# A new order of TensorE's products in attention and the first expert batch, with the other engines' orders kept

**Trace summary.** How to read it: one execution, slowest core, us unless ns; L and a number is a source line. 1 busy time by engine, 2 the same in 40 slices (tenths; PEclk the granted TensorE clock), 3 DMA queues, 4 the chain that set the end, 5 groups by cost and what they waited for, 6 DMA issues and landing times.

```text
span 178.9 us, 3632 instructions
## 1 busy us (share of the span) xinstructions
PE 152.5 (85%) x1188; PEld 128.9 (72%) x1188; DVE 132.2 (74%) x499; ACT 113.4 (63%) x269; POOL 46.7 (26%) x47
## 2 busy tenths in 40 slices
PE   6999797895499964999789999999999899969920
PEld 5787666673298642999578887979997899869920
DVE  7579889028955999328968876958999945896793
ACT  3787683834977565555496679944689376746803
POOL 5511003202001260002200220259552098202211
PEclk9999999889999999579999999999999999999995
DMA  5990630000000000000000000000000100100101
GB/s 170 314 330 12 146 94 2 4 0 0 0 0 4 0 4 0 0 0 0 5 2 0 4 0 4 0 0 2 4 0 2 59 4 0 57 4 0 52 11 59
DMA packets 10626, 6.01 MB, mean 34 GB/s; under 512 B 753, under 2 KB 10609, under 8 KB 10609
## 3 DMA queue, kind: packets, MB, share of 16 engines
q1 hardware_dynamic: 10192, 5.58, 11.1%
q10 hardware_dynamic: 416, 0.21, 0.4%
HBM read 3.69 MB, written 1.05 MB: 26 GB/s over the span
## 4 chain that ended last, share of the span: by engine, by line
PE 62%; DVE 26%; ACT 4%; issue 4%; POOL 1%; POOLq 0%; ACTq 0%; DVEq 0%
PE bank L681 15%; PE bank L486 7%; DVE negm L1208 6%; PE bank L355 5%; PE bank L356 4%; PE bank L357 4%; PE bank L352 4%; PE bank L463 3%; DVE Kb L1185 3%; PE bank L503 3%; PE bank L536 2%; DVE ST L1116 2%; DVE X L1364 2%; DVE Kb L1157 1%; PE bank L411 1%
## 5 line engine op out<-in xcount | busy, mean ns | idle before, releaser
L299 POOL TENSOR_TENSOR RS<-VE,nhalf 128x4 f32<-128x4 f32 x14 | 14.1, 1009 | 90.1 <-DVE VE L1124 90.1
L1208 DVE TENSOR_REDUCE negm<-bank 128x8 f32<-128x512 f32 x32 | 20.6, 684 | 13.9 <-PE bank L463 13.8
L1364 DVE SCALAR_TENSOR_TENSOR X<-bank,CW,X 128x128 f32<-128x128 f32 x80 | 22.5, 342 | 7.8 <-PE bank L681 7.7
L681 PEld LDWEIGHTS bank<-w2n,Pr 128*128 128x128 f32 x192 | 25.0, 191 | 2.0
L897 ACT ACTIVATE Pr<-bank 128x512 f32<-128x512 f32 x32 | 18.0, 598 | 12.4 <-PE bank L486 12.1
L681 PE MATMUL bank<-w2n,Pr 128*128 128x128 f32 x192 | 25.2, 275 | 0.0
L1019 ACT ACTIVATE Pr<-bank 128x512 f32<-128x512 f32 x27 | 16.3, 604 | 11.9 <-PE bank L357 11.8
L486 PE MATMUL bank<-Qs,Kb 128*128 128x128 f32 x128 | 19.7, 296 | 0.4 <-ACT Qs L837 0.2
L486 PEld LDWEIGHTS bank<-Qs,Kb 128*128 128x128 f32 x128 | 17.8, 208 | 2.0 <-issue 0.9
L355 PE MATMUL bank<-XH,w1h 128*128 128x512 f32 x32 | 15.2, 474 | 0.0
L315 POOL TENSOR_TENSOR Tm<-Tm 128x512 f32<-128x512 f32 x7 | 9.0, 1285 | 20.2 <-ACT Tm L1034 20.2
(11 more groups left out here) (158 smaller groups left out, 351.8 us busy)
## 6 DMA issues: line engine op xcount, KB each, us to landing
X<-in_L_attn_x SPq DMA_DIRECT2D x4, 256.0 KB, 4.0
Kb<-kone SPq DMA_DIRECT2D x8, 128.0 KB, 2.7
XP<-in_x_snake SPq DMA_DIRECT2D x3, 256.0 KB, 4.0
out<-XN SPq DMA_DIRECT2D x3, 256.0 KB, 2.2
w1n<-in_L_ffn_w SPq DMA_DIRECT2D x1, 512.0 KB, 4.8
w2n<-in_L_ffn_w SPq DMA_DIRECT2D x1, 512.0 KB, 5.9
out<-XN SPq DMA_DIRECT2D x2, 128.0 KB, 1.8
wqkv_n<-in_L_attn_w_qkv SPq DMA_DIRECT2D x1, 192.0 KB, 3.4
```

The lines of the kernel that those rows point to most:

```text
L681: i = mm(ps[output_bank(n, s)][:, s * P:(s + 1) * P], lhs[:, s * P:(s + 1) * P], w, start=True, stop=True)
L1208: V.tensor_reduce(negm[:, b % 2, s, 8 * half:8 * half + 8], bank(S1[n % 2], 8, KEYS), AX.X, ALU.max, negate=True).then_inc(S["mx"], 1)
L1364: V.scalar_tensor_tensor(out=acc[:, b, t], in0=ps[output_bank(n)][:, t * P:(t + 1) * P], scalar=CW[:, b, t, k:k + 1], in1=acc[:, b, t], op ...
```

**Starting point.**

| | before |
|---|---|
| median of 3 runs | 180.92 us (180.89 to 183.22) |
| the profiled execution's own time | 180.77 us |
| its span, first to last instruction | 178.9 us |
| mean granted clock of TensorE | 0.958 |
| busy: PE, DVE, ACT, POOL | 152.5, 132.2, 113.4, 46.7 us |

**Reference program.**

```
x = x + _layernorm(_L0_attn_ref(_layernorm(x), w_qkv, w_out))
x = x + _layernorm(_L0_ffn_ref(_layernorm(x), router_w, w1, w2, gate_up, down, gate_w))

# attention: qkv = x @ w_qkv.T; rows permuted; per batch, head and segment:
scores = einsum('bhsqd,bhskd->bhsqk', qh * scale, kd)      # kd: every second key
o = einsum('bhsqk,bhskd->bhsqd', softmax(scores), vd)      # then @ w_out.T
# experts:
probs = softmax(xf @ router_w); topw, topi = top_k(probs, 2)
h = silu(einsum('nd,edf->nef', xf, w1)); ye = einsum('nef,efd->ned', h, w2)
routed = einsum('ne,ned->nd', combine, ye)
shared = sigmoid(xf @ gate_w) * ((silu(gate) * up) @ down)
```

**Change tried.** Only the order of PE's calls changes, up to the last expert product of batch 0. The loop over the passes is written out, and the calls are put into a finer interleave: `scores_q` and `scores_k` are issued in single halves with other products between them, and `qkv` becomes two calls, `q_project` and `k_project`, that may stand apart. The two warm-up groups ahead of `max_T(0)` and one near the start move by a few places. The waits on the expert weights, which stood in front of `max_T(3)`, move to the first product that reads each of them. The loop over batches 1 to 3 after `project(3)` stays as it was.

The lists of ACT, DVE, POOL and SP are written out as well, but their instructions come in the same order as before. On DVE, three chained steps of the router used one shared counter and now signal a semaphore each; the number of waits is the same. `add_rows` (before: `residual2`) waits in addition for the signal of the `neg_mean` just ahead of it on DVE, once per batch. DVE's own wait on the constants' load is gone, since what it waits for besides comes later.

```diff
-            def qkv(b):
+            def q_project(b):
+
                 pe.wait_ge(S["xT"], b + 2)
                 pe.wait_ge(*((S["ks"], 2) if b == 1 else (S["vb"], 2 * b)))
                 mm(PBk[:], wqkv_n[:, 0], xT[:], start=True, stop=True).then_inc(S["qc"], 1)
+
+            def k_project(b):
+
+                pe.wait_ge(S["xT"], b + 2)
                 mm(PA[:, 0:KB], wqkv_n[:, 1], xT[:, 0:T:2], start=True, stop=True).then_inc(S["kc"], 1)
...
-            for n_ in ("w1hs", "w1ls", "guhs", "guls"):
-                pe.wait_ge(S[n_], 1)
-            pe.wait_ge(S["ld_w2"], 16)
-            pe.wait_ge(S["ld_dwn"], 16)
-            max_T(i)
...
+            scores_q(1, 2, (0,))
+            attend_T(0, 0)
+            attend(0, 1)
+            x_T(2)
+            scores_q(1, 2, (1,))
+            scores_q(1, 3, (0,))
...
-            def residual2(b):
-                neg_mean(1, b)
+                dve.wait_ge(nm[1], b + 1)
                 dve.wait_ge(ld_x[b], 16)
...
-                link(V.tensor_reduce(nmx[:, b, 1], EX[:, b, :, 0:E], AX.X, ALU.add))
-                dve.wait_ge(S["sm"], b + 1)
+                V.tensor_reduce(nmx[:, b, 1], EX[:, b, :, 0:E], AX.X, ALU.add).then_inc(S["sm"], 1)
...
+                dve.wait_ge(S["sm"], 2 * (b + 1))
```

More of the change, by code:

```diff
@@ new lines, in _ @@
+            scores_q(1, 1)
+            attend(0, 0)
+            values(1)
+            scores_q(1, 2, (0,))
[4 more added lines that the diff above has]
+            scores_q(1, 3, (0,))
+            scores_k(0, 2, (1,))
+            k_project(2)
+            scores_k(0, 3)
+            q_project(2)
+            attend(0, 2)
+            attend_T(0, 1)
+            select_k(2)
+            attend(0, 3)
+            attend_T(0, 2)
@@ new lines, in _ @@
+            scores_q(1, 3, (1,))
+            select_q(2, 0)
+            attend_T(0, 3)
+            max_T(1)
+            select_q(2, 1)
+            select_q(2, 2)
+            scores_k(1, 0, (0,))
+            select_q(2, 3)
+            scores_q(2, 0, (0,))
+            output_T(0)
+            scores_k(1, 0, (1,))
+            scores_q(2, 0, (1,))
+            project(0)
+            scores_q(2, 1, (0,))
+            attend(1, 0)
+            scores_q(2, 1, (1,))
+            scores_k(1, 1)
@@ new lines, in _ @@
+            values(2)
+            scores_q(2, 2, (0,))
+            x_T(3)
+            scores_q(2, 2, (1,))
+            scores_k(1, 2)
+            attend(1, 1)
+            scores_k(1, 3)
+            q_project(3)
+            k_project(3)
+            attend_T(1, 0)
+            scores_q(2, 3)
+            attend_T(1, 1)
+            attend(1, 2)
+            select_k(3)
+            attend(1, 3)
+            select_q(3, 0)
+            attend_T(1, 2)
+            attend_T(1, 3)
+            max_T(2)
@@ L711, in _ @@
+            scores_k(2, 2, (0,))
+            scores_q(3, 2, (1,))
+            values(3)
+            scores_k(2, 2, (1,))
+            router(0)
+            scores_k(2, 3, (0,))
+            attend_T(2, 0)
+            attend_T(2, 1)
+            scores_k(2, 3, (1,))
+            attend(2, 2)
+            scores_q(3, 3)
+            attend(2, 3)
             gate(0)
-            output_T(i - 1)
-            moe_in(i - 2)
-            scores_k(i, 0, (0,))
+            attend_T(2, 2)
+            attend_T(2, 3)
@@ L1070, in _ @@
+            normalise_3(2, (0, 1, 2))
+            attended(3, 3)
             silu(0, 4)
@@ L1202, in q_rows, with maxima @@
                 V.tensor_copy(Qs[0:MROW, b % 2, G - 1], PBk[0:MROW, :]).then_inc(S["qs_d"], 1)
-            def maxima(b, s):
-                for half in range(2):
+            def maxima(b, s, halves=(0, 1)):
+                for half in halves:
                     n = (b * NT + s) * 2 + half
@@ new lines, in _ @@
+            spread_x(2)
+            gather(0, 2)
+            maxima(1, 1)
+            neg_mean(0, 2)
+            maxima(1, 2)
+            q_low(2)
+            k_low(2)
+            spread_x(3)
+            gather(0, 3)
+            divide(0, 0)
+            neg_mean(0, 3)
+            maxima(1, 3)
+            max_split(1)
+            k_blocks(2)
+            divide(0, 1)
+            max_rows(1)
+            q_rows(2)
+            maxima(2, 0)
+            maxima(2, 1)
+            spread_y(0)
@@ new lines, in _ @@
+            gather(1, 0)
+            maxima(2, 2)
+            neg_mean(1, 0)
+            add_rows(0)
+            spread_r(0)
+            gather(2, 0)
+            q_low(3)
+            k_low(3)
+            divide(1, 0)
+            neg_mean(2, 0)
+            maxima(2, 3)
+            max_split(2)
+            k_blocks(3)
+            divide(1, 1)
+            max_rows(2)
+            q_rows(3)
+            maxima(3, 0)
+            maxima(3, 1)
+            spread_y(1)
+            gather(1, 1)
```

714 lines of the change are left out of this document (388 added, 326 removed), and 2 rows, old and new, of the table names.

**Estimate beforehand.** Before 90 us no engine was the bound, the engines waiting for each other; from 90 us on PE was. Terms -3.6 - 2.9 - 5.3 + 0 + 0.3 + 0.3 = -11.2 us from 180.77 gave 169.6 us, range 167 to 172.

**After the run.** Run time went down by 6.5%.

The changed kernel takes 168.09 us (median of 4 runs, 167.78 to 169.91). The kernel before, run beside it on the same chip, takes 180.9 us (178.85 to 183.22). The ratio is 0.9348 with a 95% interval of 0.9235 to 0.946: faster by 6.5%. The profiled execution takes 168.20 us with a span of 166.2 us. The forecast was 169.6 us.

What follows compares the result with a forecast made beforehand.

Steps and rivals of the forecast that it cites:

- the 3.6 us of pass 0: Up to mq of batch 1: half of `scores_q(1, 2)` ahead of `x_T(2)` brings ACT's q earlier, gaining 3.6 us.
- rival 1: In passes 0 and 2 the clock falls as before, losing up to 5.2 us: 171 to 175 us, chance 0.23.
- The 0.6 to 0.7 us of the start: At the start `x_T(1)` moves ahead of a `select_q_0`, so ACT's row comes 0.6 to 0.7 us earlier.
- Pass 1: Second attention pass: DVE's waits and the excess of `neg_mean` shrink from 5.8 to 2.9 us, gaining 2.9 us.
- The excess of `neg_mean`: In pass 1 `neg_mean` takes 1.89 us while GpSimd works; of 1.7 us of excess 1.2 stay.
- Pass 2: Third attention pass: DVE's waits shrink from 6.7 to 1.4 us, gaining 5.3 us if the clock stays up.
- clock share of 3.2 us: Of the 5.3 us gained in pass 2, some 3.2 us come from the clock staying up.
- The last stage: Batch 3's attention with batch 0's experts: PE is the bound; effect -0.7 to +1.0 us, taken as 0.
- From `project(3)` on both programs are equal, and what follows is 57.2 us in both: Part from `project(3)` to the end: claimed unchanged at 57.2 us.
- small terms: Costs of the added wait of `add_rows` on DVE (0.3 us) and of PE's extra switches between products (0.3 us).
- Rival 2: In the passes ACT's and DVE's unchanged lists hand the gain back: 179 to 182 us, chance 0.11.
- Rival 3: From `attend_T(0, 2)` to `max_T(1)` PE's list waits for others, at half clock: 184.5 us and above, chance 0.04.

Runs made afterwards that it cites:

- experiment 1: Changed kernel with only PE's calls put back into their old order: 177.62 us, ratio to the kernel before 0.9885.
- experiment 2: PE's list in the new order up to the end of pass 0, in the old order behind it: 177.45 us, ratio to the kernel before 0.9859.
- experiment 3: Kernel before with `output_T(0)` and `output_T(1)` moved behind all four `select_q`: 177.12 us, ratio 0.986.
- experiment 4: Kernel before with products nobody reads added in PE's idle time, ahead of `x_T(2)` and each `output_T`: 177.75 us, ratio 0.9836.
- experiment 10: Changed kernel with PE's old order from `max_T(3)` on, `gate(0)` behind it: 168.11 us, ratio to the kernel before 0.931.
- experiment 6: Changed kernel with the router's old signals (one shared counter) on VectorE: 169.28 us, ratio to the kernel before 0.9618.
- experiment 7: Kernel before with the added wait of `add_rows` on `neg_mean`, and without DVE's wait on the constants' load: 179.52 us, ratio 0.9925.
- experiment 8: Kernel before with one wait per batch that orders nothing added in `residual2`, the wait on the constants kept: 178.8 us, ratio 0.9894.
- experiment 9: Changed kernel without the added wait of `add_rows` on its `neg_mean`: 168.25 us, ratio to the kernel before 0.9347.
- experiment 5: Changed kernel with `output_T(0)` and `output_T(1)` put back ahead of the third `select_q`: 174.67 us, ratio to the kernel before 0.9743.
- experiment 11: Changed kernel with calls moved at four places in DVE's, ACT's and PE's lists: 167.58 us, ratio to the kernel before 0.9522.
- experiment 12: Kernel of experiment 11 with GpSimd's long subtraction on the expert weights held until a DVE copy of q: 166.48 us, ratio to the kernel before 0.9439.

**Why the prediction was right, step by step.**

**The walks of PE and DVE were right.** mq was forecast at 42.0, about 61 and 78 to 79 us and stands at 41.87, 61.24 and 78.47; `project(3)` near 110.5, measured 110.14. In pass 0 each step holds: `x_T(2)` ends at 32.47 (32.4), DVE's wait is 1.61 us (1.7), `q_low` starts at 36.60 (36.8).

**What the 3.6 us of pass 0 are made of was only half right.** The walk sets them down to the order, without the term for the clock that pass 2 has; only rival 1 prices it, at half of 3.6, 1.8 us. Of the 3.14 us in the pass 1.6 are the order (experiments 1 to 3; in experiment 3 the clock is full through the whole pass), and 1.5 are the clock that had fallen at 34 us in the profile of before and did not in the profile after. The 0.6 to 0.7 us of the start were too much: the order gives 0 to 0.4 there (experiment 1), and the rest of the 0.62 came because the profiled execution of before was late. So the 3.6 us were met, with a start and a clock share that don't belong to the move of one half of `scores_q`.

**Pass 1** gave 2.37 us for 2.9. The waits left before `scores_q` are 0.59 and 0.32 us (I had 0.5 and 0.15), and ACT's q costs 0.20 (0.5). The excess of `neg_mean` is the mis-sized one: I left 1.2 us, and it is 1.44 at 57.95 us, with 0.47 more in its neighbour at 52.90, 1.9 in all and more than before's 1.7. The sum of what is left has a second term of 0.5 us that the walk doesn't name; no wait of DVE in the pass answers to it. **Pass 2** gave 5.7 us for 5.3: DVE waits 0.44 us for `scores_q`, where I had left 1.4 in all. Its clock share of 3.2 us fits: the old order with a full clock in this pass (experiment 4) takes 19.7 us, which leaves 2.5 for the order, of which moving `output_T` alone gives 0.9 (experiment 3). The price of 1.49 us for `scores_k` at the half clock is mixed, since the clock rose at 78 us, before its end; the sum doesn't use it.

**The last stage** (0 taken, -0.7 to +1.0) costs 0.23 us, and 0.1 in experiment 10. The added wait, put at 0.3 us in all, costs 0.1 us or nothing. The switches of products were not measured by themselves; the stages add up without the 0.3 us taken for them.

**"From `project(3)` on both programs are equal, and what follows is 57.2 us in both" was the wrong step.** The products are equal, the time is not: 56.0 to 56.1 us. The 1.1 us go with small edits of VectorE's list, not with PE's order and not with what those edits order (experiments 6 to 8). That they work by shifting VectorE's instructions is what is left to suppose; it is not shown.

**The clock.** Rival 1 did not come about in the profiled execution, and no execution of the changed kernel or of experiments 6, 9 and 10 was below 0.973 (20 executions). The kernel before had 0.938 to 0.988 in 38 executions beside the experiments. In the two at 0.987 and 0.988, on the second chip, it took 175.82 and 175.92 us, and the changed kernel at 0.990 to 0.992 took 167.78 to 168.20. The changed kernel with the old signals, run on that second chip too, took 167.81 at 0.991, so the chip doesn't make this difference. So the medians' difference of 12.8 us falls into 7.9 at nearly equal clock, of which 1.1 go with VectorE's list at the end and 6.8 with PE's order, and 4.9 that go with the clock. The 6.8 agree with the stages at equal clock: 1.6, 2.4 and 2.5 us in the passes and 0 to 0.4 in the prologue, less 0.1 to 0.2 in the last stage.

Beside the stages' 12.7 us, the forecast's sum of 11.2 lacks 1.5: 1.1 at the end and 0.6 of small terms, while the misses of pass 1 (0.5 too much) and pass 2 (0.4 too little) and those of pass 0 with the prologue (0.2 too little) and the last stage (0.2 too much) nearly cancel.

That the clock holds is itself an effect of the order. Experiment 5 shows it: one pause of 2.25 us put back in two passes, and eleven of twelve executions fall to 0.945 to 0.965, while twenty executions of the kernels of experiments 6, 11 and 12 on the same chip have 0.972 to 0.992. What exactly makes it fall at one place and not at another stays open: with the same order of PE's products it fell at 34 and 72 us in the kernel before, at 42, 69 and 86 in experiment 1, at 42 and 69 in experiment 7, and at 34, 44 and 71 in experiment 8.

**Rival 2** (the other engines hold the passes) is refuted for the change, but it names what was left: bending ACT's and DVE's lists, with one half of `scores_q` on PE, gave 1.9 us more in the passes (experiment 11), and GpSimd's another 1.0 (experiment 12). Rival 3 did not come about; at its knot `attend_T(0, 2)` waited 0.26 us for DVE's `divide` at 39.76 us, and DVE did not wait for `scores_q(1, 3)`.

**What to carry to other kernels.**

Where no engine is full, ask who stands in front of the engine that waits: a product that waits for another engine belongs behind those that don't, in halves if need be. Compare stages only at the same granted clock, and look at the clock of several executions before a stage's length is believed; a pause removed can pay twice. And where a stage with equal instructions changes by 1 us, try edits that order nothing before you explain it by what the change does.

**What was not expected of the hardware.**

Waits that order nothing took 1.1 us off the end of a program of 179 us. A tiny product of DVE (128x32) took 1.02 us instead of 0.19 when it started 0.33 us behind an addition of GpSimd (1.30 us, 128x512), and the usual 0.19 when it started 0.01 us ahead of it; `neg_mean` (128x4) took 1.59 us beside GpSimd's 2.38 us subtraction and 0.15 without it. The clock fell in stretches of 3 to 4 us, or of about 7, at places that differ between kernels with the same order of products, also where PE had been busy (at 34 us), and its mean differs between executions of one kernel (0.938 to 0.988). "Advanced Engine Details and Errata" of the Trainium skill (section "VectorE Performance Modes") says that VectorE's second port is shared with GpSimd, and that GpSimd's instructions and those of VectorE that use two ports block each other. The two slow rows agree, as both end within 0.05 us of GpSimd's instruction. That they use two ports, no row shows, and not every instruction is held: two reciprocals of 128x4 beside the same addition, at 153.28 and 153.38 us, took 0.18 and 0.15 us, as without it.
